# Self-attention of a fused decoder layer: steps taken in pairs on TensorE, and the rope's two products in one VectorE instruction

## The edit

The 64 steps become one loop of 32 pairs of an even and an odd step, unrolled over all groups. In a pair TensorE does, in this order: the transposes of the even step before, a half, the transposes of the odd step before, a projection of values, a half, the scores of both steps of the next pair, the value products of both steps of the pair before. So whole-array work, work on 64 rows and work on 64 columns come once each. The even scores of a pair lie in one bank and the odd ones in two, and the scores of a pair wait for all maxima of the pair before. All three copies of transposed probabilities are ScalarE's. One VectorE instruction of 1,024 elements makes both rope products of a half, with a table shared by queries and keys; the factor of the scores goes into the maximum. A copy of each group's features is dropped, and the scatters are dealt out by pair.

```diff
+        def v_fill(G):
+            return [("v", (G + 1) // 2, (G + 1) % 2)] if 0 < G < PAIRS - 1 else []
+
+        def halves_of(G):
+            return [("half", i) for i in (2 * G + AHEAD, 2 * G + AHEAD + 1) if i < SU * NG]
...
-        SCATTER_AT = {(2, 10): 2, (2, 11): 1, (2, 12): 2, (2, 13): 1, (2, 14): 2, (2, 15): 1, (2, 16): 2, (2, 17): 2,
-                      (3, 0): 1, (3, 1): 1, (3, 2): 1, (3, 3): 1, (3, 4): 1, (3, 5): 1, (3, 6): 1, (3, 7): 1, (3, 8): 2, (3, 9): 1,
-                      (3, 10): 2, (3, 11): 2, (3, 12): 2, (3, 13): 1, (3, 14): 1, (3, 15): 1, (3, 16): 3}
+        SCATTER_AT = {22: 3, 23: 3, 24: 3, 25: 3, 26: 3, 27: 2, 28: 3, 29: 4, 30: 6, 31: 6}
...
+            def normalised_probs(u):
+                w = 128 * (u % 2 + 1)
+                pool.wait_ge(c_ri, u + 1)
+                p4 = Pc[:, u % 4, :, :, 0:w].rearrange("p r m k -> p (r m) k")
+                pool.tensor_tensor(p4, p4, rinv[:, u % 4, 0:4].unsqueeze(2).to_broadcast([128, 4, w]), ALU.mult).then_inc(c_pn, 1)
+
+            def pair_step(G):
+                g, n = divmod(G, PPG)
+                if G < PAIRS:
+                    normalised_probs(2 * G)
...
+                for i in scatters(G):
+                    scatter(i)
+                if G < PAIRS:
+                    normalised_probs(2 * G + 1)
+                for step in halves_of(G)[1:]:
+                    pool.wait_ge(s_xu, spare_count(step) + 1)
+                    rotate(step[1] // 4, step[1] // 2 % 2)
...
+            def exps(u, order):
+                w = 128 * (u % 2 + 1)
+                for i, r in enumerate(order):
+                    act.wait_ge(c_nm, 2 * u + i + 1)
+                    for mm in range(2):
+                        c = 2 * r + mm
+                        last = act.activation(Pc[:, u % 4, r, mm, 0:w], Pc[:, u % 4, r, mm, 0:w],
+                                              ACT.Exp, bias=negmax[:, u % 4, r, mm:mm + 1], scale=-1.0,
+                                              accum_out=rsum[:, u % 4, c:c + 1])
+                    last.then_inc(c_e, 1)
...
+            def pair_step(G):
+                g, n = divmod(G, PPG)
+                if G < PAIRS:
+                    exps(2 * G, (0, 1))
+                if G >= 1:
+                    act.wait_ge(c_t, 3 * (G - 1) + 1)
+                    if G >= 2:
+                        act.wait_ge(c_pv, G - 1)
+                    act.activation(PTc[:, 0, 0, :], bank[4], ACT.Copy).then_inc(c_pt[0], 1)
+                if G >= 2:
+                    keep(G - 2)
...
+                if G < PAIRS:
+                    exps(2 * G + 1, (1, 0))
+                if G >= 1:
+                    for i, r in enumerate((0, 1)):
+                        act.wait_ge(c_t, 3 * (G - 1) + 2 + i)
+                        act.activation(PTc[:, 1, r, :], bank[5 - r], ACT.Copy).then_inc(c_pt[1 - r], 1)
...
-                    for j, tab in ((half, half), (2 + half, 1 - half)):
-                        last = nc.vector.scalar_tensor_tensor(
-                            rp[:, w, j, :].rearrange("p (b n) -> p b n", b=2),
-                            src.rearrange("p (b n) -> p b n", b=2), ccol[:, col:col + 1],
-                            cs[:, 2 * w + tab, :].unsqueeze(1).to_broadcast([128, 2, S]), ALU.add, ALU.mult)
+                    col = 2 + 2 * HQ * half + HQ * w + sg % HQ
+                    last = nc.vector.scalar_tensor_tensor(
+                        rp[:, w, 2 * half:2 * half + 2, :], src.unsqueeze(1).to_broadcast([128, 2, GT]), ccol[:, col:col + 1],
+                        cs[:, :, :, :].rearrange("p t b n -> p t (b n)"), ALU.add, ALU.mult)
...
+            def self_max(u):
                 w = 128 * (u % 2 + 1)
-                if SU * g + u >= 4:
-                    dve.wait_ge(c_t, 2 * (SU * g + u - 3))
-                for r in range(2):
-                    dve.wait_ge(c_s, 2 * (SU * g + u) + r + 1)
+                G = u // 2
+                if G >= 2:
+                    dve.wait_ge(c_t, 3 * (G - 1))
+                dve.wait_ge(c_s, 2 * G + 2)
+                for r in (1, 0) if u % 2 else (0, 1):
+                    scores, at = (bank[1 + r], 0) if u % 2 else (bank[0], r * 2 * w)
                     for mm in range(2):
-                        last = masked_low(Pc[:, u % 4, r, mm, 0:w], score_bank(u + SU * g, r)[:, mm * w:(mm + 1) * w],
-                                          maskc[:, S - w:S], negmax[:, u % 4, r, mm:mm + 1])
+                        last = masked_low(Pc[:, u % 4, r, mm, 0:w], scores[:, at + mm * w:at + (mm + 1) * w],
+                                          maskc[:, S - w:S], negmax[:, u % 4, r, mm:mm + 1], -HD ** -0.5)
                     last.then_inc(c_nm, 1)
...
+            def pair_step(G):
+                g, n = divmod(G, PPG)
+                if G < PAIRS:
+                    inverted(2 * G)
...
+                halves = halves_of(G)
+                for step in halves[:1]:
+                    read_spare(step)
...
+                for step in v_fill(G):
+                    read_spare(step)
...
+                for step in halves[1:]:
+                    read_spare(step)
+                if G < PAIRS:
+                    inverted(2 * G + 1)
...
+                if G + 1 < PAIRS:
+                    self_max(2 * G + 2)
+                    self_max(2 * G + 3)
...
+            def self_scores(G):
+
+                hq, k0 = G % PPG // 2, G % 2 * S
+                if G % 2 == 0:
                     for i in range(2):
-                        pe.wait_ge(s_qr[i], 128 * (HQ * g + hq + 1))
-                heads = [score_bank(u + SU * g, r)[:, 0:2 * w].rearrange("p (m k) -> p m k", m=2) for r in range(2)]
-                for r in range(2):
-                    if 2 * (SU * g + u) + r >= 3:
-                        pe.wait_ge(c_nm, 2 * (SU * g + u) + r - 2)
-                for mm in range(2):
-                    for r in range(2):
-                        rows = slice(64 * r, 64 * r + 64)
-                        last = nc.tensor.matmul(heads[r][:, mm, :], QR[rows, hq % 2, mm, q * 128:(q + 1) * 128],
-                                                KR[rows, hq % 2, mm, k0:k0 + w],
-                                                start=True, stop=True, skip_group_check=True)
-                        if mm:
-                            last.then_inc(c_s, 1)
+                        pe.wait_ge(s_qr[i], 128 * (G // 2 + 1))
+                if G:
+                    pe.wait_ge(c_nm, 4 * G)
+
+                def tile(o, r, mm):
+                    rows = slice(64 * r, 64 * r + 64)
+                    w, q = 128 * (o + 1), 2 * (G % 2) + o
+                    dst = bank[1 + r][:, mm * w:(mm + 1) * w] if o else bank[0][:, (2 * r + mm) * w:(2 * r + mm + 1) * w]
+                    return nc.tensor.matmul(dst, QR[rows, hq % 2, mm, q * 128:(q + 1) * 128], KR[rows, hq % 2, mm, k0:k0 + w],
+                                            start=True, stop=True, skip_group_check=True)
+
+                tile(0, 0, 0)
+                tile(1, 1, 0)
+                tile(0, 0, 1).then_inc(c_s, 1)
+                tile(1, 0, 0)
+                tile(1, 1, 1)
+                tile(1, 0, 1)
+                pe.wait_ge(c_s, 2 * G + 1)
+                tile(0, 1, 0)
+                tile(0, 1, 1).then_inc(c_s, 1)
...
+            def turn_even(G):
+                pe.wait_ge(c_pn, 2 * G + 1)
+                if G:
+                    pe.wait_ge(c_pt[0], 2 * G)
+                for r in range(2):
                     for mm in range(2):
-                        for kt in range(nk):
+                        c = (2 * r + mm) * 128
+                        last = nc.tensor.transpose(bank[4][:, c:c + 128], Pc[:, 2 * G % 4, r, mm, 0:128], ident[:, :])
+                last.then_inc(c_t, 1)
+
+            def turn_odd(G, r):
+                pe.wait_ge(c_pn, 2 * G + 2)
+                if r == 0 and G:
+                    pe.wait_ge(c_pt[1], G)
+                if r == 1:
+                    pe.wait_ge(c_pt[0], 2 * G + 1)
+                for mm in range(2):
+                    for kt in range(2):
+                        c = (2 * mm + kt) * 128
+                        last = nc.tensor.transpose(bank[5 - r][:, c:c + 128], Pc[:, (2 * G + 1) % 4, r, mm, kt * 128:(kt + 1) * 128],
+                                                   ident[:, :])
+                last.then_inc(c_t, 1)
+
+            def pair_values(G):
+                hq, half = G % PPG // 2, G % 2
+                if G < 2:
+                    pe.wait_ge(s_xu, SPARE_BASE)
+                else:
+                    pe.wait_ge(y_read, spare_count(("v", G // 2, half)) + 1)
+                if G:
+                    pe.wait_ge(c_raw, G)
+                pe.wait_ge(c_pt[0], 2 * G + 2)
+                pe.wait_ge(c_pt[1], G + 1)
+                for o in range(2):
+                    for mm in range(2):
+                        for kt in range(o + 1):
                             for r in range(2):
```

(136 more changed lines are left out.)

349 lines of the change are left out of this document (124 added, 225 removed).

## The program it belongs to

```python
xn = _rmsnorm(x, gamma1)
q = (xn @ q_w + q_b).reshape(b, s, H, HD).transpose(0, 2, 1, 3)
k = (xn @ k_w + k_b).reshape(b, s, H, HD).transpose(0, 2, 1, 3)
v = (xn @ v_w + v_b).reshape(b, s, H, HD).transpose(0, 2, 1, 3)
q = _rope(q, theta)    # concat(x1*cos - x2*sin, x1*sin + x2*cos), x1 and x2 the even and odd columns
k = _rope(k, theta)
scores = jnp.einsum('bhqd,bhkd->bhqk', q, k) * scale
scores = jnp.where(causal, scores, -jnp.inf)
attn = jax.nn.softmax(scores, axis=-1)
ctx = jnp.einsum('bhqk,bhkd->bhqd', attn, v)
attn_out = ctx.transpose(0, 2, 1, 3).reshape(b, s, H * HD) @ o_w + o_b + xn
an = _rmsnorm(attn_out, gamma2)
# then a shared expert and 3 of 31 routed experts for each token
```

## Baseline

| What | Value |
|---|---|
| median of 3 runs (lowest to highest) | 865.15 us (864.69 to 865.67) |
| the profiled execution, its span | 866.09 us, 864.3 us |
| TensorE matmuls busy | 794.6 us (92%) |
| VectorE busy | 690.2 us (80%) |
| ScalarE busy | 575.0 us (67%) |
| GpSimd busy | 558.9 us (65%) |
| GpSimd's division of the probabilities, 64 of them | 442.2 us (first start) to 733.3 us (last start) |

### Profiler output for the unedited kernel

How to read it: one execution, slowest core, us unless ns; L and a number is a source line. 1 busy time by engine, 2 the same in 40 slices (tenths; PEclk the granted TensorE clock), 3 DMA queues, 4 the chain that set the end, 5 groups by cost and what they waited for, 6 DMA issues and landing times.

```text
span 864.3 us, 17397 instructions
## 1 busy us (share of the span) xinstructions
PE 794.6 (92%) x5325; PEld 526.0 (61%) x5325; DVE 690.2 (80%) x2498; ACT 575.0 (67%) x1449; POOL 558.9 (65%) x630
## 2 busy tenths in 40 slices
PE   5799999999879999999889999999999888989995
PEld 2344444444466767766546676667667556889774
DVE  3788888888788988889878859985995895475688
ACT  3588788777489999999656646655654556354345
POOL 4888888888663333333367748674788888564663
PEclk9899999999989999999999999999999999999998
DMA  8300000000005111100222322221223127264212
GB/s 242 118 2 1 0 1 0 1 0 1 0 25 137 45 55 57 39 1 2 50 58 66 74 50 51 59 65 41 62 75 86 50 71 226 86 183 139 70 42 70
DMA packets 57851, 51.88 MB, mean 60 GB/s; under 512 B 11586, under 2 KB 43042, under 8 KB 57762
## 3 DMA queue, kind: packets, MB, share of 16 engines
q1 hardware_dynamic: 55394, 46.05, 19.4%
q0 software_dynamic: 2304, 4.72, 1.9%
q10 hardware_dynamic: 64, 0.02, 0.0%
HBM read 21.66 MB, written 12.32 MB: 39 GB/s over the span
## 4 chain that ended last, share of the span: by engine, by line
PE 53%; POOL 19%; DVE 14%; issue 8%; ACT 5%; ACTq 0%; DVEq 0%; POOLq 0%
PE psum L2094 5%; PE psum L2265 5%; DVE area L1518 4%; PE psum L2127 4%; POOL area L989 4%; PE psum L2111 4%; PE psum L2402 3%; PE psum L2462 3%; PE psum L2422 3%; PE psum L2324 3%; PE psum L2153 3%; POOL area L898 3%; PE psum L2440 3%; PE psum L1978 2%; POOL slot_in L977 2%
## 5 line engine op out<-in xcount | busy, mean ns | idle before, releaser
L989 POOL TENSOR_TENSOR area<-area,rinv 128x512 f32<-128x512 f32 x64 | 94.2, 1472 | 64.6 <-DVE rinv L1839 64.2
L1298 ACT ACTIVATE area<-area,negmax 128x128 f32<-128x128 f32 (+1 forms) x256 | 112.7, 443 | 18.7 <-DVE negmax L1518 18.4
L1145 ACT ACTIVATE area<-area,negmax 128x256 f32<-128x256 f32 x256 | 108.8, 504 | 0.3
L1518 DVE CUSTOM_DVE_ANT_0 area<-psum,area 128x256 f32<-128x256 f32 x256 | 93.1, 420 | 19.4 <-PE psum L2079 18.6
L1506 DVE SCALAR_TENSOR_TENSOR area<-psum,ccol,cs 128x512 f32<-128x512 f32 x128 | 89.4, 740 | 22.2 <-PE psum L2127 22.0
L1518 DVE CUSTOM_DVE_ANT_0 area<-psum,maskc 128x128 f32<-128x128 f32 (+1 forms) x256 | 75.8, 351 | 9.3 <-PE psum L2153 9.3
L2127 PE MATMUL psum<-area,qkw 128*128 128x512 f32 x128 | 72.4, 648 | 7.4 <-DVE area L1506 4.8
L2094 PE MATMUL psum<-ident,area 128*128 128x128 f32 x512 | 70.6, 278 | 9.1 <-DVE area L1558 7.6
L2094 PEld LDWEIGHTS psum<-ident,area 128*128 128x128 f32 x512 | 56.6, 142 | 18.5 <-issue 11.1
L1288 ACT ACTIVATE area<-psum 128x512 f32<-128x512 f32 x32 | 19.1, 597 | 72.1 <-PE psum L2462 72.0
L2440 PEld LDWEIGHTS psum<-ident,area 128*128 128x128 f32 x384 | 45.0, 142 | 35.5 <-issue 25.5
(11 more groups left out here) (315 smaller groups left out, 2091.7 us busy)
## 6 DMA issues: line engine op xcount, KB each, us to landing
area<-area SPq DMA_DIRECT2D x256, 64.0 KB
slot_out<-area SPq DMA_DIRECT2D x17, 256.0 KB, 2.4
area<-slot_in SPq DMA_DIRECT2D x8, 512.0 KB, 4.0
slot_in<-gate SPq DMA_DIRECT2D x5, 768.0 KB, 4.5
area<-in_L_ffn_re_w SPq DMA_DIRECT2D x14, 256.0 KB, 3.9
area<-in_mask_BxSxS_ik SPq DMA_DIRECT2D x8, 256.0 KB, 3.7
area<-in_L_attn_W SPq DMA_DIRECT2D x5, 256.0 KB, 6.2
area<-in_x SPq DMA_DIRECT2D x4, 256.0 KB, 3.3
```

Source lines behind the costliest of these rows:

```text
L989: pool.tensor_tensor(p4, p4, rinv[:, u % 4, 0:4].unsqueeze(2).to_broadcast([128, 4, w]), ALU.mult)\
L1145: last = act.activation(P[:, n % 4, r, mm, :], P[:, n % 4, r, mm, :], ACT.Exp, bias=negmax[:, n % 4, r, mm:mm + 1], scale=-1.0)
L1298: last = act.activation(Pc[:, u % 4, r, mm, 0:w], Pc[:, u % 4, r, mm, 0:w], ACT.Exp, bias=negmax[:, u % 4, r, mm:mm + 1], scale=-1.0, accu ...
L1518: return nc.vector.tensor_tensor_reduce(out=dst, in0=scores, in1=mask, scale=1.0, scalar=HIGHEST, op0=ALU.add, op1=ALU.min, accum_out=low)
```

## Measured

The kernel now needs 1.2% more time.

The changed kernel takes 875.36 us (median of 7 runs, 872.75 to 876.99) against 865.12 us for the kernel before (8 runs, 864.38 to 866.25): a ratio of 1.0115, 95% interval 1.0098 to 1.0131. It is slower by about 10 us. The profiled execution took 876.88 us, with a span of 875.1 us.

The account below looks back on a forecast made before the run. The prediction took TensorE's own list to set the pace in most of the self-attention. From 865 us it took 16 us for shape changes and 4 us in the last eleven pairs: 845 us, 830 to 860 us in 8 cases of 10.

Parts of the forecast that it names:

- The shape changes: On TensorE in self-attention: four fewer tile-shape changes a pair at 0.19 us each, 0.76 us a pair, 16 us over 21 pairs.
- the work of a pair on the other engines leaves slack against TensorE's: In the self-attention pairs, other engines have time to spare beside TensorE, so waits costing 38 us were thought less likely.
- a rival that would make the kernel slower: Scores wait for maxima, value products for ScalarE's copies: 1.2 us in each of 32 pairs, 879 us; chance of slower 0.09.
- The last eleven pairs: Where scatters and divisions are in the chain: only 4 us counted of the 8 that the shapes would give.
- the number of scatters stays: In the last eleven pairs scatters and divisions keep their number, so only 4 us of 8 was counted.

## Review

### Why the prediction was wrong

It forecast 845 us, 830 to 860 us, and faster; the kernel takes 875.36 us, slower by 1.15% (interval 0.98% to 1.31%).

The shape changes: right. TensorE's list changes its tile shape about seven times a pair before and three times after, and four fewer at 0.19 us each were to give 0.76 us a pair, 16 us over 21 pairs. In the 17 pairs before pair 19 that have no picking in the changed kernel the traces show 10.88 and 5.78 us less, 16.7 us. Most of it is TensorE's own time: for the same 408 value products, 272 scores, 204 transposes and 68 half products it fell from 115.8 to 104.9 us (each counted to its end or to the start of the next), and a matmul of the value projections, 64 before and 68 after, from 0.265 to 0.219 us. That is 13.9 us, 0.8 us a pair; the rest is less standing, and pieces of a group's end that now lie in other rows. A half behind transposes takes 0.87 us, behind value products it took 1.06 us, and now both halves stand among whole-array work. The Trainium skill ("TensorEngine Tiling (Array Packing)", section "Key Properties") says that a change of tiling mode drains TensorE; the 0.19 us that a half lost behind value products agrees with it.

The step that failed is the sentence that the work of a pair on the other engines leaves slack against TensorE's. It holds for a plain pair, where VectorE is busy for 5.75 of 7.02 us, and was taken for every pair. Three of the 32 pairs (12, 20 and 28) also carry VectorE's picking of the three experts of each token of the group before. Before, it took 3.1 us and its pairs cost hardly more than others (9.44 us for the first, against 8.88 us for the pair ahead of it). In the changed kernel 3.1 us more would not fit into the 1.27 us that VectorE has to spare, and the first two pickings took 6.0 us each, the third 5.1. Those places take 7.64, 7.31 and 7.02 us more than before, 22 us in all, more than the whole gain. **This is the main cause of the slowdown**: with the picking of the first two groups cut into thirds over three pairs the two places shrank by 6.15 and 8.51 us and the kernel took 867.0 us, 0.31% over the kernel before in place of 1.15%. Of those 14.7 us the median time shows 7.3. In the trace 4.1 us came back behind pair 21, where that kernel's scatters and ranking were dealt anew; the other 3 us are not located, the traced execution being the fastest of its ten.

Three things make a lump of 3 us cost 7 us, and the runs do not price each by itself. First its length: the picking took 6.0 us and not 3.1, beside GpSimd's instructions (below). In two traces that differ in no engine's list up to there, a third picking of 5.17 us went with 27.63 us from pair 26 to 28, and one of 2.91 us with 24.42 us. Second its place: it stands ahead of the maxima that ScalarE and then TensorE wait for. With the first picking moved behind the maxima its pair fell from 15.71 to 12.51 us; since the picking itself also fell from 5.98 to 3.96 us there, the 3.2 us are place and length together. With it moved ahead of the maximum the kernel before took 870.1 us, 0.74% more, and again the picking got longer, 4.9 us in place of 3.1. Third the closed loop: behind the maxima too TensorE stood 3.18 us, then for the bank of a half that VectorE had not read. By the program each product of a pair on VectorE is awaited within the pair or the next, and a plain pair is down to 7.02 us. After the stand TensorE ran its next work at the lower clock: the projection of values took 1.91 us, against 1.03 us in plain pairs, and together with the transposes, the half and the scores beside it that is 2.4 us of the first place (0.42, 0.88, 0.88 and 0.22).

The prediction named a rival that would make the kernel slower: the scores of a pair wait for all maxima of the pair before, and copies stand behind ScalarE's exponentials. It was the right mechanism with the wrong spread: not 1.2 us in each of 32 pairs, but 7 us in three. That its 879 us lies near the 875.4 us measured is luck: it summed 38 us of waits over all pairs, of which the plain ones have almost none.

The last eleven pairs, where GpSimd scatters: 4 us of gain had been counted. Apart from the third picking they and the tail lost 5.0 us (-1.70, +2.68 and +4.05 us). From pair 28 to the end it is 150.2 us against 143.4, 6.7 us more. With six scatters put behind the division in the last two pairs the kernel took 871.5 us, some 3 us less. With the first output product of the last group put ahead of the last odd transposes, in place of behind the last value products, the tail fell from 124.5 to 121.3 us, but the pair ahead of it grew by 2.1 to 2.3 us, so this place was worth about 1 us. With both mended 2.9 us of the 6.7 stayed (146.3 us), and their cause is open. The prediction's reason for counting less there, that the number of scatters stays, held; their place did not, and the place was in the diff.

Still open: thirds, scatters and output product together gave 862.6 us, not 845. The third picking was left whole in that kernel, its scatters were packed into fewer pairs, and by the traces it was 13.6 us ahead of the kernel before at pair 23 and 1.7 us ahead at pair 31 (90.8 us from one to the other, against 78.9 us). Of these 11.9 us, 9.9 are TensorE standing (19.2 against 9.4 us): 7.3 us for GpSimd's division (before 4.1) and 5.8 us for ScalarE's copies of the transposes (before 0.3), and the mean granted clock there is 0.87 against 0.98. What these two engines in turn waited for was not tried.

### What to carry to other kernels

When a pipeline is tightened until one engine is full in the plain rounds, price the rounds that aren't plain: list for each engine what it does in its fullest round, and compare that with the new period, not the mean with the mean. Work that nobody waits for soon belongs in pieces behind the work that is waited for, and into rounds where its engine stands; measure its length at the new place, since it can change with what runs beside it. A move of a few instructions in an engine's list (scatters ahead of a division, an output product behind a wait) is as much of the change as the new loop.

### What the runs showed of the hardware

Some of VectorE's small instructions on SBUF waited for whole GpSimd instructions. A cast of 32 elements took 1.35 us beside a division by GpSimd and ended within 0.05 us of it (549.03 and 548.98 us); placed where GpSimd stood it took 0.17 us. Three comparisons took 2.76 us beside GpSimd's two additions (two of them 1.30 and 1.34 us, the third 0.27), and 0.68 us else. The index searches beside the same division kept their 0.18 us. The Trainium skill ("SBUF — State Buffer", section "SBUF: two separate sides") calls the port pair that VectorE and GpSimd share "an exclusive lock, not a bandwidth split", held for the whole instruction; on VectorE's side it names instructions with two SBUF inputs or in a two-port mode. The comparisons, which have two inputs, agree; whether the cast runs in such a mode no run here shows.

After a stand of 5.94 us TensorE's work took almost twice as long for the next 4 us (1.91 against 1.03 us for the same four products). The granted clock had fallen during the stand: it was 0.51 from 553.7 to 560.6 us, so 1.2 GHz almost throughout, and 1.00, 2.4 GHz, in the plain pair from 494.35 to 501.37 us. Over the profiled execution the mean granted clock was 0.985 in the kernel before and 0.959 in the changed one.
